# Spreading the output attentions' second scalars over the partitions: transposes of a broadcast column in place of fp32 products

**Profiler page.** The page is one execution under the profiler, slowest core; times in us unless marked ns, Lnnn a source line. Parts: engine busy times, 40 slices in busy tenths (PEclk is TensorE's granted clock), DMA queues, the critical chain, the costliest instruction groups (busy, mean ns, idle before and its releaser), DMA issues. The chain is left out here.

```text
span 196.4 us, 3772 instructions; the slowest of 8 cores (195.5 to 196.4 us)
## 1 busy us (share of the span) xinstructions
PE 186.0 (95%) x1279; PEld 168.3 (86%) x1279; DVE 141.8 (72%) x379; ACT 135.4 (69%) x284; POOL 107.8 (55%) x152
## 2 busy tenths in 40 slices
PE   4999989999999999999999999998978999999994
PEld 4988778798998898989989989898968998899794
DVE  0697898989687293596698576379565997798752
ACT  3529759869998994689999959863598446723410
POOL 4322089664255657683445976556866447945600
PEclk9999999999999999999999999999999999999999
DMA  4999000099200000003003002104200000000033
GB/s 130 249 255 355 33 0 0 5 252 133 73 2 0 0 5 0 0 2 110 0 0 110 1 0 60 52 0 123 92 0 3 0 0 3 0 0 3 4 105 107
DMA packets 8802, 11.13 MB, mean 57 GB/s; under 512 B 968, under 2 KB 6736, under 8 KB 8656
## 3 DMA queue, kind: packets, MB, share of 16 engines
q1 hardware_dynamic: 8784, 10.90, 19.7%
HBM read 9.85 MB, written 1.05 MB: 55 GB/s over the span
## 5 line engine op out<-in xcount | busy, mean ns | idle before, releaser
L1296 DVE TENSOR_TENSOR pT_lo<-banks,pT_hi 128x512 fp32r<-128x512 f32 x40 | 26.5, 684 | 10.0 <-ACT pT_hi L820 10.0
L892 ACT ACTIVATE p<-p,nm 128x512 f32<-128x512 f32 x40 | 28.5, 722 | 1.3 <-DVE nm L1279 1.3
L1254 DVE CUSTOM_DVE_ANT_0 q<-mask,banks,some 128x512 f32<-128x512 bf16 x36 | 25.1, 744 | 4.7 <-issue 2.1
L1689 POOL TENSOR_TENSOR h_lo<-yb,h_hi 128x512 fp32r<-128x512 f32 x14 | 18.0, 1295 | 14.4 <-ACT h_hi L820 14.4
L820 ACT ACTIVATE pT_hi<-banks 128x512 fp32r<-128x512 f32 x40 | 22.6, 599 | 4.1 <-PE banks L554 3.5
L1684 POOL TENSOR_SCALAR yb<-yb 128x512 f32<-128x512 f32 x20 | 12.5, 630 | 22.7 <-ACT yb L917 22.7
L554 PE MATMUL banks<-ident,p 128*128 128x128 f32 x144 | 19.5, 276 | 0.4 <-DVE pT_lo L1296 0.4
L917 ACT ACTIVATE yb<-banks 128x512 f32<-128x512 f32 x20 | 11.4, 593 | 11.4 <-PE banks L415 11.4
L871 ACT ACTIVATE p<-q,f1col 128x512 f32<-128x512 f32 x28 | 18.6, 722 | 0.1
L413 PE MATMUL banks<-Wo_hi,h_hi 128*128 128x256 f32 x64 | 18.4, 287 | 0.0
L554 PEld LDWEIGHTS banks<-ident,p 128*128 128x128 f32 x144 | 16.1, 140 | 2.5 <-DVE pT_lo L1296 1.3
(11 more groups left out here) (218 smaller groups left out, 607.1 us busy)
## 6 DMA issues: line engine op xcount, KB each, us to landing
p<-adj SPq DMA_DIRECT2D x2, 512.0 KB, 7.5
xb<-x SPq DMA_DIRECT2D x2, 512.0 KB, 10.3
p<-L_gnn_W_out SPq DMA_DIRECT2D x1, 1024.0 KB, 12.9
turned_heads<-W_heads_turned SPq DMA_DIRECT2D x1, 768.0 KB, 11.2
xa<-x SPq DMA_DIRECT2D x2, 256.0 KB, 3.9
y<-L_gnn_W_heads SPq DMA_DIRECT2D x2, 256.0 KB, 6.9
yb<-L_gnn_W_heads SPq DMA_DIRECT2D x2, 256.0 KB, 10.7
xa<-adj_turned SPq DMA_DIRECT2D x1, 512.0 KB, 5.0
```

Source lines behind the costliest of these rows:

```text
L892: nc.scalar.activation(p[:, t, :], p[:, t, :], ACT.Exp, bias=nm[:, n % 2, t:t + 1], accum_out=rsum[:, t:t + 1]).then_inc(unit_exp, 1)
L1254: nc.vector.tensor_tensor_reduce(out=q[:, t, :], in0=mask[:, t, :], in1=psum("row", n)[:, :], scale=some[:, t:t + 1] if n else 1.0, scalar ...
L1296: tt(pT[1][:, jt, :], psum(tr_step(n), jt)[:, :], f32(pT[0][:, jt, :]), ALU.subtract).then_inc(probs_lo, 1)
L1689: tt(lo, part, f32(hi), ALU.subtract).then_inc(elu_lo_made, 1)
```

**Old kernel.**

- time, median of 3: 198.4 us (198.31 to 198.77)
- span of the profiled execution: 196.4 us
- TensorE busy, matmuls: 186.0 us, 95% of the span, 1279 matmuls
- VectorE busy: 141.8 us, 72%
- ScalarE busy: 135.4 us, 69%
- GpSimd busy: 107.8 us, 55%
- line 528, the products of the change: 16 matmuls, 275 ns median, 113.0 to 139.2 us
- granted TensorE clock: nine tenths or more of full speed in all 40 slices

**Computes.**

```python
def _gat_heads(x, adj, W, a):
    O = W.shape[-1]
    Wh = jnp.einsum('bnf,hfo->bhno', x, W)
    f1 = jnp.einsum('bhno,ho->bhn', Wh, a[:, :O])
    f2 = jnp.einsum('bhno,ho->bhn', Wh, a[:, O:])
    e = f1[:, :, :, None] + f2[:, :, None, :]      # f2: one scalar for each column of e
    e = jnp.where(e > 0, e, LEAKY_ALPHA * e)
    e = jnp.where(adj[None, None] > 0, e, NEG_INF)
    attn = jax.nn.softmax(e, axis=-1)
    return jnp.einsum('bhnm,bhmo->bhno', attn, Wh)

h = jax.nn.elu(_gat_heads(enc_inputs, adj, W_heads, a_heads))   # four heads
h = jnp.transpose(h, (0, 2, 1, 3)).reshape(B, N, -1)
out = _gat_heads(h, adj, W_out[None], a_out[None])[:, 0]        # the output attention
out = jax.nn.elu(out)
ffn = jnp.maximum(out @ w1 + b1, 0.0) @ w2 + b2
y = ffn + out                                                   # then a layer norm
```

**Change tried.** For the output units only, each of the four matmuls that multiply the broadcast column `fo[:, t, 1:2]` by the fp32 identity becomes a call of `transpose` with the same operands: the column, repeated 128 times along the free axis, is the stationary operand, and its transpose has the same row of scalars on every partition. `tp` is `nc.tensor.transpose`, `mm` is `nc.tensor.matmul`. The spreads of the heads' units, which multiply by a selector, stay as they are.

```diff
                     pe.wait_ge(f2_made, 2 * b + 2)
                     for t in range(NT):
-                        last = mm(to[:, cols(t)], fo[:, t, 1:2].broadcast_to([P, P]), ident[:, :], start=t == 0, stop=t == NT - 1,
-                                  skip_group_check=True)
+                        last = tp(to[:, cols(t)], fo[:, t, 1:2].broadcast_to([P, P]), ident[:, :])
                     last.then_inc(unit_row, 1)
```

**Effect.** New time over old: 0.997, so close to no change.

The kernel after takes 197.87 us (median of 20 runs) against 198.58 us for the kernel before in the same measurement, a ratio of 0.997 with a 95% interval of 0.9957 to 0.9982. That is 0.36 to 0.85 us faster: a small gain that is clear of noise.

What follows compares the result with a forecast made beforehand. TensorE was taken to bound the kernel where the change acts; two spreads saving 0.40 us each give 0.80 us, 198.4 to 197.6 us, and with 0.1 us kept back the forecast was 197.7 us, between 197.2 and 198.3.

Steps and rivals of the forecast that it cites:

- the 0.10 kept back: Between and after the spreads: 0.1 us of the 0.80 us gain lost to ScalarE's and VectorE's fixed orders, both engines being busy.
- half as many matmuls in a spread: In each output spread: four transposes, 0.10 us apiece, replace eight matmuls, so 0.40 us in place of 0.80.
- Both spreads on the path: First spread has no slack behind it; from the second a chain of waits leads to the end: 2 x 0.40 us.
- TensorE's gap of 0.70 us ahead of the second spread: Before the matmul at 137.66: waits for VectorE's `pT_lo`, behind work that awaited TensorE's projection, so it should move forward too.
- The rival of the prediction: In both spreads: column loads don't hide behind transposes, 1.86 us in place of 0.80, giving 200.5 us; chance of slower 0.07.

**Why the prediction was right, and where it was short.**

The prediction was 197.7 us (197.2 to 198.3) from 198.4; measured were 197.87 us from 198.58, a ratio of 0.997 (0.9957 to 0.9982), which applied to 198.4 is 197.8. Measured once more, the same kernel had a ratio of 0.9986 (0.9969 to 1.0004), so the gain in the metric is a few tenths of a microsecond and not known closer. The mechanism was right; that the number came out so close is in part luck, as two terms were off in opposite directions: the two spreads gave 0.87 us for 0.80, and 0.23 us of it was lost for the 0.10 kept back.

**The main cause: half as many matmuls in a spread.** The prediction read that an fp32 product is two matmuls and a transpose one, at 0.10 us each, so that a spread would fall from 0.80 to 0.40 us. It fell to 0.35. With each transpose issued twice, eight matmuls in all, the spread took 0.79 us, so the four left out are worth 0.44 us, 0.11 each. That kernel was back at the time of before: ratio 0.9998 (0.998 to 1.0016), mean span of all cores 195.99 us against 195.93 (standard errors 0.06 and 0.03). So the gain is TensorE time and nothing else in the transpose. The Trainium skill, "TensorE: Matmul & The Clock Gate", section "Terms", has transpose mode four times faster for fp32. Here it halves the number of matmuls, 0.35 us a spread for 0.80, little more than two times, and the measurement decides.

**Both spreads on the path: right.** The prediction held that TensorE has no slack behind the first spread, and that the last unit's mask, exponential and normalising hang on the second. The distance from the first spread to the second fell by 0.39 us on the core compared, and that from the second to the last transposes by 0.46, while the rest of the kernel kept its length. With transposes in the first spread alone the mean span of all cores fell by 0.35 us (standard error 0.07), with them in the second alone by 0.29 (0.08). TensorE's gap of 0.70 us ahead of the second spread, in which it waits for VectorE, didn't eat the gain: with transposes in the first spread alone the gap stayed 0.70 us and the second spread came 0.4 us sooner after the first, so the VectorE work it waits for came earlier too.

**The term that was off: 0.1 us kept back for the fixed orders of ScalarE and VectorE.** The size was too small, and the mechanism another one. What was met instead is a wait of VectorE for GpSimd. A core that doesn't wait for GpSimd's work on the weights gains 0.87 us from the first spread to the last transposes (36.22 to 35.35 us on core 0); averaged over cores and executions the kernel gained 0.64 (standard error 0.09). The difference, 0.23 us, goes to cores on which VectorE meets GpSimd. VectorE comes to `sn` and `nm`, its small operations on two columns that prepare the last unit's exponential, 4.01 us after the second spread, where it was 4.47, but GpSimd's split of the feed-forward weights ends when their transfer allows, 3.56 to 4.82 us after it (3.56 to 4.53 in the one profile before). In the profile before no core had GpSimd more than 0.06 us beyond VectorE's start; after it, the latest core had it 0.81 us beyond, three of the four small operations there waited for the GpSimd instruction in progress, the first of them 0.83 us for 0.15, and that core took 1.1 us more to the last transposes. That the meeting came only with the change is not shown: with transposes in the first spread alone, where VectorE comes as late as before, two cores had GpSimd 0.42 us beyond VectorE's start, at no cost in the distance. The metric is the slowest of eight cores, so one such core spoils the execution. Two kernels show it from either side. With GpSimd kept busy 1.3 us longer all eight cores waited, at least 11.74 us from the second spread to the last transposes in place of 10.55, and the kernel took 199.2 us against 198.31. With 1.1 us of GpSimd's work on those weights left out no core waited for it, and the mean span was 0.85 us under that of the kernel before. How much of the median this costs is less sharp: in the same measurement the unchanged kernel after was 0.49 us above the one with the work left out in the median, and 0.21 us in the mean span, with a standard error of 0.10.

**The rival of the prediction didn't come.** It was that the loads of a broadcast column stand in series with the transposes, which would have given 200.5 us. The loads became shorter, 0.135 us in place of 0.190, and ran beside the matmuls: with a matmul of 0.27 us, four loads and matmuls in series would be 1.6 us, and the four filled 0.35.

**What to carry to other kernels.**

Where fp32 data are only moved by a product with an identity or spread over partitions, a transpose of the same operands does it in half of the matmuls; count the matmuls that the trace shows for one call, and take the price from the distance between starts, not from the duration. To know whether such a time is worth itself, compare distances between fixed points of the path on every core, as they show 0.4 us that a median of the slowest core barely does. And before an engine is moved earlier, look at what it will run beside: VectorE had at worst met a GpSimd instruction, whose start hangs on a DMA, for 0.06 us in the profile before; 0.46 us earlier it met it for up to 0.81 us. One profile isn't enough to know such a margin, since the end of that instruction scattered by over a microsecond from core to core.

**What was not expected of the hardware.**

A VectorE operation on two columns, 0.15 us by itself, took up to 1.27 us when a GpSimd instruction was running, and in the rows shown it ended within 0.03 us of that instruction's end. A meeting isn't always paid for: with GpSimd ending 0.57 us after VectorE's `sn` began, core 2 of the kernel after showed 0.58 us for `sn` and still 10.55 us to the last transposes; with 0.56 us core 5 of its second profile paid 1.0 us. A few hundredths decide there whether VectorE's last `nm` falls ahead of GpSimd's next long instruction, `oh_lo`: on the first of these cores `nm` began at 142.96 and `oh_lo` at 142.97, on the second `nm` at 143.15 and `oh_lo` at 143.14.

With GpSimd kept busy longer a second cost came on top. On core 7, where that work ended latest, TensorE waited 2.68 us for GpSimd's `oh_lo`, until 145.75 us; the other cores waited 1.52 to 1.84 us, and those of the kernel after 1.32 to 1.43. Windows of core 7: length, busy time and count of TensorE, its loads, VectorE, ScalarE and GpSimd, then the granted clock as a share of full speed, and the DMA.

```profile
145.00:145.50 0.50, 0.00 (x0) 0.00 (x0) 0.50 (x2) 0.32 (x1) 0.50 (x1) 0.50 0.00 0
```

```profile
144.00:146.00 2.00, 0.25 (x1) 0.28 (x2) 1.97 (x4) 0.90 (x3) 1.71 (x3) 0.74 0.00 0
146.00:148.00 2.00, 2.00 (x10) 2.00 (x11) 1.09 (x4) 2.00 (x6) 2.00 (x3) 0.50 0.00 0
...
152.00:154.00 2.00, 2.00 (x21) 2.00 (x19) 0.35 (x1) 1.07 (x4) 0.61 (x2) 1.00 0.00 0
```

During the idle time the granted clock fell to half, 1.2 GHz, and it was full again from 152 us on. In between, matmuls of 128x256 followed each other at 0.21 us, where those of the same lines on core 6 of the kernel after, at full clock, did at 0.12. In the nine executions of that kernel behind its mean span 28 of 72 cores had a mean clock under 0.995; in the kernel before none of 216 had, and in the kernel after none of 72. Those 28 cores had a mean span of 196.86 us, the other 44 one of 196.06. So a wait of TensorE can cost more than its own length; that this is why the kernel came out above its expected range fits these numbers, but no run separates it: in the profile the core that lost the clock is also the one that waited longest.
